# Sorted graph stages: one operand of VectorE's large operations in PSUM, and one PSUM buffer for the block sums

### Which function is being tuned?

```python
# first graph layer: attention
h_fwd = h @ W_forward.T                     # 256 -> 64
h_rev = h @ W_reverse.T
messages = h_fwd[src] * direction[:, 0:1] + h_rev[src] * direction[:, 1:2]
scores = leaky_relu(einsum('ef,hf->eh', messages, attn_forward[0]), 0.2)   # 4 heads
exp_scores = jnp.exp(scores - scores.max(axis=0, keepdims=True))
sum_exp = segment_sum(exp_scores, dst, num_segments=N)
norm = exp_scores / (sum_exp[dst] + 1e-10)
outs = [segment_sum(messages * norm[:, hd:hd + 1], dst, num_segments=N) for hd in range(H)]
...
# second graph layer
agg = segment_sum(x[src], dst, num_segments=N)
h = einsum('nf,hf->nh', x + agg, W) + b
```

### What does the change do?

In `sorted_graph`, constants and factors are copied to PSUM, and VectorE's large operations read one operand there: the iota row of the comparison that makes the one-hot matrices, the difference row of the move matrix, the edge factors, the second product, and the exponentials, which ScalarE now writes both to SBUF (for the sums) and to PSUM (for the weighting). The product of rows and factors is split into three operations and the message sum into two (scores first, messages after them). The factors of group n + 1 are copied at the end of group n. To make room, the block sums `psB` have one PSUM buffer in place of two: the matmuls of a group wait for the addition of the group before. The last two groups are taken out of the loop.

```diff
@@ -469,10 +469,18 @@
         move = [m.sb(f"move{s}", [P, W]) for s in range(2)]
         wsum = [m.sb(f"wsum{s}", [P, C]) for s in range(2)]
         psW = [m.ps(f"psW{s}", [P, 512]) for s in range(2)]
-        psB = [m.ps(f"psB{s}", [P, 2, 512]) for s in range(2)]
+        psB = m.ps("psB", [P, 2, 512])
+        psI = m.ps("psI", [P, 512])
+        iota, diff = psI[:, 0:P], psI[:, P:P + W]
         if weigh:
+            psP = m.ps("psP", [P, T, OF])
+            psE = m.ps("psE", [P, T, H])
+            at_attr, at_sc = P + W, P + W + 4 * T
+            attr = [psI[:, at_attr + 2 * T * s:at_attr + 2 * T * (s + 1)].rearrange("p (t a) -> p t a", a=2)
+                    for s in range(2)]
+            prod_sc = psI[:, at_sc:at_sc + T * H].rearrange("p (t h) -> p t h", h=H)
             val = [m.sb(f"val{s}", [P, T, C]) for s in range(2)]
-            prod = m.sb("prod", [P, T, 2, MC])
+            prod = m.sb("prod", [P, T, MC])
             msg = m.sb("msg", [P, T, MC])
             sco = m.sb("sco", [P, T, H])
         else:
@@ -491,6 +499,9 @@
         wsum_ready = m.sem("wsum_ready")
         moved = m.sem("moved")
         added = m.sem("added")
+        consts_ready = m.sem("consts_ready")
+        attr_ready = m.sem("attr_ready")
+        prod_ready = m.sem("prod_ready")
         block = stack.enter_context(nc.Block())
 
         @block.gpsimd
@@ -513,22 +524,25 @@
                 nc.vector.tensor_scalar(stage[s][:, :], gr.src[:, at(n, T)], N - 1, 0,
                                         ALU.min, ALU.max).then_inc(src_staged, 1)
 
-            def add_sums(n, s):
+            def put_attr(n, s):
+                nc.vector.tensor_copy(attr[s], weigh.attr[:, at(n, T), :]).then_inc(attr_ready, 1)
+
+            def add_sums(n):
 
                 b = dve.value_load(gr.base[0:1, at(n)], min_val=0, max_val=VB)
                 dve.wait_ge(moved, n + 1)
                 wait(dve, added, n)
                 nc.vector.tensor_tensor(ACC[:, bass.ds(b, 2), :], ACC[:, bass.ds(b, 2), :],
-                                        psB[s][:, :, 0:C], ALU.add).then_inc(added, 1)
+                                        psB[:, :, 0:C], ALU.add).then_inc(added, 1)
 
             STEPS = 3 if weigh else 0
 
-            def group(n, s):
+            def group(n, s, last_one=False):
                 link = Steps(dve, step, n * STEPS)
 
                 def mark_places():
                     wait(dve, summed, n - 1)
-                    nc.vector.tensor_tensor(hot[s][:, :, :], gr.iota[:, 0:P].unsqueeze(1).to_broadcast([P, T, P]),
+                    nc.vector.tensor_tensor(hot[s][:, :, :], iota.unsqueeze(1).to_broadcast([P, T, P]),
                                             gr.rel[:, at(n, T)].unsqueeze(2).to_broadcast([P, T, P]),
                                             ALU.is_equal).then_inc(hot_ready, 1)
 
@@ -538,39 +552,60 @@
                 put(n + 2, s)
                 if weigh:
 
-                    nc.vector.tensor_tensor(prod[:, :, :, :],
-                                            rows[s][:, :, :].rearrange("p t (a c) -> p t a c", a=2),
-                                            weigh.attr[:, at(n, T), :].unsqueeze(3).to_broadcast([P, T, 2, MC]),
+                    dve.wait_ge(attr_ready, n + 1)
+
+                    def factor(a, width):
+                        return attr[s][:, :, a:a + 1].to_broadcast([P, T, width])
+
+                    nc.vector.tensor_tensor(prod[:, :, :], rows[s][:, :, 0:MC], factor(0, MC), ALU.mult)
+                    nc.vector.tensor_tensor(psP[:, :, :], rows[s][:, :, MC:MC + OF], factor(1, OF), ALU.mult)
+                    nc.vector.tensor_tensor(prod_sc, rows[s][:, :, MC + OF:], factor(1, H),
                                             ALU.mult).then_inc(rows_used, 1)
                     mark_places()
                     dve.wait_ge(rows_used, n + 1)
                     wait(dve, val_ready, n)
-                    link(nc.vector.tensor_tensor(msg[:, :, :], prod[:, :, 0, :], prod[:, :, 1, :], ALU.add))
                     nsc = msg[:, :, OF:MC]
+                    link(nc.vector.tensor_tensor(nsc, prod[:, :, OF:MC], prod_sc, ALU.add))
                     link.mark(nc.vector.tensor_tensor(weigh.smax[:, :, :], weigh.smax[:, :, :], nsc, ALU.max))
                     link(nc.vector.scalar_tensor_tensor(sco[:, :, :], nsc, 0.2, nsc, ALU.mult, ALU.max))
                     assert link.n == STEPS
                     nc.vector.tensor_tensor(sco[:, :, :], sco[:, :, :],
                                             weigh.shift[:, :].unsqueeze(1).to_broadcast([P, T, H]),
                                             ALU.subtract).then_inc(scores_ready, 1)
+                    nc.vector.tensor_tensor(msg[:, :, 0:OF], prod[:, :, 0:OF], psP[:, :, :],
+                                            ALU.add).then_inc(prod_ready, 1)
+                    dve.wait_ge(prod_ready, n + 1)
                     dve.wait_ge(weights_ready, n + 1)
                     for hd in range(H):
                         last = nc.vector.tensor_tensor(
                             val[s][:, :, hd * OF:(hd + 1) * OF], msg[:, :, 0:OF],
-                            val[s][:, :, H * OF + hd:H * OF + hd + 1].to_broadcast([P, T, OF]), ALU.mult)
+                            psE[:, :, hd:hd + 1].to_broadcast([P, T, OF]), ALU.mult)
                     last.then_inc(val_ready, 1)
+                    if not last_one:
+                        put_attr(n + 1, 1 - s)
                 wait(dve, moved, n - 1)
-                nc.vector.tensor_scalar(move[s][:, :], gr.diff[:, :], gr.off[:, at(n)], None,
+                nc.vector.tensor_scalar(move[s][:, :], diff, gr.off[:, at(n)], None,
                                         ALU.is_equal).then_inc(move_ready, 1)
                 if not (isinstance(n, int) and n < 2):
-                    add_sums(n - 2, s)
+                    add_sums(n - 2)
 
             def body():
+                nc.vector.tensor_copy(iota, gr.iota[:, 0:P]).then_inc(consts_ready, 1)
+                nc.vector.tensor_copy(diff, gr.diff[:, :]).then_inc(consts_ready, 1)
+                dve.wait_ge(consts_ready, 2)
                 for s in range(2):
                     put(s, s)
-                pairs(dve, G1, group)
+                if weigh:
+                    put_attr(0, 0)
+                for s in range(2):
+                    group(s, s)
+                with dve.Fori(1, G1 // 2 - 1) as i:
+                    for s in range(2):
+                        group(i * 2 + s, s)
                 for n in (G1 - 2, G1 - 1):
-                    add_sums(n, n % 2)
+                    group(n, n % 2, n == G1 - 1)
+                for n in (G1 - 2, G1 - 1):
+                    add_sums(n)
 
             when(dve, flag, body)
 
@@ -585,7 +620,9 @@
                 if weigh:
                     act.wait_ge(scores_ready, n + 1)
                     wait(act, summed, n - 1)
-                    nc.scalar.activation(val[s][:, :, H * OF:C], sco[:, :, :], ACT.Exp).then_inc(weights_ready, 1)
+                    nc.scalar.activation(val[s][:, :, H * OF:C], sco[:, :, :], ACT.Exp)
+                    wait(act, val_ready, n)
+                    nc.scalar.activation(psE[:, :, :], sco[:, :, :], ACT.Exp).then_inc(weights_ready, 1)
                 if not (isinstance(n, int) and n < 1):
                     take_window(n - 1, 1 - s)
 
@@ -600,9 +637,9 @@
             def onto_blocks(n, s):
                 pe.wait_ge(wsum_ready, n + 1)
                 pe.wait_ge(move_ready, n + 1)
-                wait(pe, added, n - 1)
+                wait(pe, added, n)
                 for half in range(2):
-                    last = nc.tensor.matmul(psB[s][:, half, 0:C], move[s][:, half * P:(half + 1) * P], wsum[s][:, :],
+                    last = nc.tensor.matmul(psB[:, half, 0:C], move[s][:, half * P:(half + 1) * P], wsum[s][:, :],
                                             start=True, stop=True)
                 last.then_inc(moved, 1)
 
```

### Where does the old version spend its time?

One profiled execution on the slowest core, in us unless ns is written; L12 is line 12 of the kernel. 1 busy time (PEld: TensorE's weight loads), 2 busy tenths in 40 slices (PEclk: granted clock), 3 DMA queues, 4 the chain that ended last, 5 costly groups with the idle time before them and its releaser, 6 DMA issues. The chain is left out here.

```text
span 5737.1 us, 81430 instructions
## 1 busy us (share of the span) xinstructions
PE 4291.8 (75%) x25112; PEld 3884.7 (68%) x25112; DVE 3505.1 (61%) x6325; ACT 2134.1 (37%) x3672; POOL 2995.3 (52%) x2722
## 2 busy tenths in 40 slices
PE   3555555554999999999999998265555555489999
PEld 3444444444899999999999997144444444289999
DVE  6666666666777777777777777832222222667776
ACT  2000000002666666666666665110000000266666
POOL 1777777763655555555555553057777777000000
PEclk8888788885999999999999999688888888799999
DMA  3111111112222122222222221633333333110000
GB/s 104 50 50 50 50 50 50 50 44 93 51 56 56 50 56 56 51 54 58 53 52 53 56 56 34 210 100 97 97 97 97 97 98 97 48 56 22 18 22 16
DMA packets 182402, 365.83 MB, mean 64 GB/s; under 512 B 58802, under 2 KB 94876, under 8 KB 178140
## 3 DMA queue, kind: packets, MB, share of 16 engines
q0 software_dynamic: 99328, 177.64, 12.9%
q1 hardware_dynamic: 79180, 177.97, 8.9%
q10 hardware_dynamic: 3600, 6.56, 0.4%
HBM read 305.18 MB, written 56.79 MB: 63 GB/s over the span
## 5 line engine op out<-in xcount | busy, mean ns | idle before, releaser
L1383 POOL DMA_INDIRECT rgraph_rows<-t_src,rgraph_stage x1024 | 1195.3, 1167 | 914.2 <-DVE rgraph_val L1457 609.6
L503 POOL DMA_INDIRECT gin_rows<-t_row,gin_stage x832 | 851.7, 1024 | 497.4 <-issue 262.5
L1601 PE MATMUL rgraph_sums<-rgraph_wide,rgraph_hot 128*128 128x340 f32 x6144 | 1029.2, 323 | 57.3 <-DVE rgraph_wide L1470 50.6
L503 POOL DMA_INDIRECT att_rows<-t_msg,att_stage x832 | 896.1, 1077 | 267.8 <-issue 265.7
L1601 PEld LDWEIGHTS rgraph_sums<-rgraph_wide,rgraph_hot 128*128 128x128 f32 x6144 | 966.2, 191 | 79.4 <-DVE rgraph_wide L1470 51.6
L1470 DVE TENSOR_TENSOR rgraph_wide<-rgraph_hoth,rgraph_part 128x680 fp32r<-128x680 f32 x1024 | 830.3, 863 | 310.2 <-PE rgraph_sums L1601 286.4
L617 PE MATMUL att_psW<-att_val,att_hot 128*128 128x260 f32 x1664 | 570.7, 517 | 525.7 <-DVE att_val L558 314.8
L617 PE MATMUL gin_psW<-gin_rows,gin_hot 128*128 128x256 f32 x1664 | 563.3, 512 | 479.7 <-DMA gin_rows<-t_row,gin_stage 267.3
L617 PEld LDWEIGHTS att_psW<-att_val,att_hot 128*128 128x128 f32 x1664 | 433.5, 267 | 662.7 <-issue 566.1
L617 PEld LDWEIGHTS gin_psW<-gin_rows,gin_hot 128*128 128x128 f32 x1664 | 433.1, 267 | 609.8 <-issue 519.6
L1512 ACT ACTIVATE rgraph_hot<-rgraph_iota,rout_lo 128x384 fp32r<-128x384 f32 x1024 | 546.0, 604 | 229.8 <-PE rgraph_sums L1601 216.7
(11 more groups left out here) (265 smaller groups left out, 6235.8 us busy)
## 6 DMA issues: line engine op xcount, KB each, us to landing
rgraph_lob<-t_lo SPq DMA_DIRECT2D x128, 512.0 KB, 3.6
t_y<-rgraph_y SPq DMA_DIRECT2D x100, 256.0 KB, 2.2
addex_y<-t_y SPq DMA_DIRECT2D x25, 1024.0 KB, 5.0
rgraph_rows<-t_src,rgraph_stage POOLq DMA_INDIRECT x1024, 2.7
att_rows<-t_msg,att_stage POOLq DMA_INDIRECT x832, 2.5
gin_rows<-t_row,gin_stage POOLq DMA_INDIRECT x832, 2.8
all_X<-x_in SPq DMA_DIRECT2D x1, 6400.0 KB, 21.2
t_hT<-proj_hT SPq DMA_DIRECT2D x25, 256.0 KB, 2.0
```

Source lines behind the costliest of these rows:

```text
L503: pool.indirect_dma_start(out=rows[s][:, t, :], out_offset=None, in_=table, in_offset=bass.IndirectOffsetOnAxis(ap=stage[s][:, t:t + 1], a ...
L1383: pool.indirect_dma_start(out=rows[s][:, t, :], out_offset=None, in_=table_src, in_offset=bass.IndirectOffsetOnAxis(ap=stage[s][:, t:t + 1 ...
L1601: done = nc.tensor.matmul(sums[:, b, 0:H3 * SC], hot[:, t, b * P:(b + 1) * P], wide[c % 2][:, p, t - c * TC, :, :].rearrange("p n c -> p ( ...
```

### How fast was the old version?

| | before |
|---|---|
| median of three runs | 5750.73 us |
| profiled execution, its own time | 5738.96 us |
| span of its profile | 5737.1 us |
| granted TensorE clock, mean | 0.884 |
| busy in the span: PE, VectorE, ScalarE, GpSimd | 75%, 61%, 37%, 52% |
| attention stage, 140 to 1276 us (1136 us): busy PE, VectorE, ScalarE, GpSimd | 649.35, 725.07, 54.70, 873.02 us |
| second graph stage, 3780 to 4876 us (1096 us): the same | 637.88, 251.83, 38.80, 833.80 us |
| one gather's issue on GpSimd, attention stage: min / median / max | 941 / 947 / 1768 ns |
| the same, second graph stage | 942 / 949 / 1687 ns |

### What was expected?

GpSimd's unbroken gather issues were taken to bound both stages. The time before, less 108 us in the first stage and 62 us in the second, plus about 8 us left over, gave 5,588 us, between 5,570 and 5,640.

### Did it help?

The kernel now needs 3.2% less time.

The changed kernel takes 5565.25 us (median of four runs, 5563.04 to 5570.27) where the kernel before took 5751.39 us beside it: a ratio of 0.9683, with a 95% interval of 0.9671 to 0.9696, so 186 us or 3.2% less. The profiled execution after has a span of 5568.4 us, 168.7 us less than before.

What follows compares the result with a forecast made beforehand.

Steps and rivals of the forecast that it cites:

- what bounds the stages: Both sorted graph stages: end when GpSimd has issued its 832 gathers without a break; eight gathers set 11.0 and 10.7 us per group.
- the holding of GpSimd: Gather issues: VectorE reading two SBUF tensors shuts GpSimd out, 1.57 us an issue against 0.95; one PSUM operand nearly removes this.
- the split of the message addition: VectorE's group work: splitting products and messages and copying factors adds about 0.7 us to 7 us, and stays off the path.
- the whole 108 us of excess in the attention stage: First stage's 832 issues: (1077 - 947) ns each, 108 us, should nearly vanish with one operand in PSUM.
- 170 us of excess: Issues of both stages: 108 us in the first and 62 us in the second, nearly all to vanish.
- 8 us left to three small operations: First stage: three 32-element operations still reading SBUF twice, and the copies into PSUM, keep about 8 us.
- the medians before, 947 and 949 ns: Gather issues of first and second stage: subtracted from means of 1077 and 1024 ns to get the excess.
- the row that showed an addition from PSUM as harmless: Issue beside the addition with a PSUM operand (L521): took 0.95 us, against 1.57 beside the two-SBUF-operand comparison (L531).
- the added work stays off the path: VectorE per group: about 0.7 us added to 7 us fits the 10.0 us that eight undisturbed issues need.
- the half speed that I had named as the danger: Broadcast PSUM operands at half speed: VectorE needs about 12.5 us per first-stage group, time about 5,840 us; slower given 0.04.
- The single block buffer: Block sums: waits for an addition VectorE makes right after the values, long before TensorE finishes its eight products, so no delay.

### Why the forecast had the direction and the cause, but missed the range

The main cause of the gain is that GpSimd's gathers are no longer held up by VectorE. Both stages end when the last of 832 gathers has been issued; the time in which GpSimd was busy with these 1,664 issues fell from 1747.8 to 1571.9 us, 175.9 us less, and the span of the profiled execution by 168.7 us. An issue, the time in which GpSimd is busy starting one gather, takes about 0.945 us when nothing disturbs it. Before, some issues of nearly every group took 1.1 to 1.8 us, because a VectorE instruction that read two operands from SBUF held them to its end (397 of the 399 issues over 0.97 us end 0.81 to 0.83 us after one).

**Right: what bounds the stages, and that the holding of GpSimd, not VectorE's own work, is what could be saved.** VectorE's work per group even rose, by my estimate from 7.1 to 7.4 us (725.07 us of 1136 at 11.2 us per group before, 742.67 of 1020 at 10.1 after), and the time still fell. The operand place is shown by undoing it alone: with the operands back in SBUF, and every instruction of the change kept, the issues of the second stage went back from 945 to 1022 ns and those of the attention stage from 944 to 987, 99.3 us in all, and the kernel took 5667.94 us, 69 us below the kernel before beside it in place of 182 to 186. With only the iota row of the comparison in PSUM, in the old order of work, the second stage fell from 1024 to 946 ns. The Trainium skill ("SBUF — State Buffer", SBUF: two separate sides) says that a VectorE instruction with two SBUF inputs and a GpSimd one that reads SBUF need the same port pair, and that whichever starts first keeps it for the whole instruction. The trace agrees for single long instructions: an issue of 1.57 us, 0.62 us too long, ends its wait with the 1.22 us comparison that had begun before it, and weightings that began with an issue or up to 0.07 us after it did not hold it.

**Wrong: the split of the message addition counted as added work only.** I had put the whole 108 us of excess in the attention stage down to the operands' place. But the change also cuts the message addition in two, scores first, and with that alone, all operands in SBUF, the stage's mean issue fell from 1077 to 992 ns and the kernel by 81 us. An issue is held only by what VectorE is running about 0.13 us after the issue began, if that had begun before the issue; the first half was tested by these runs, the second is read from their traces. In some 96 of the 104 groups of the kernel before three issues met the product, the 0.72 us message addition and the first weighting, because GpSimd's regular pace brought the same three together in group after group. Moving the long addition away from that moment freed the second issue, and the third now began before the weighting. With that order in place only 820.9 - 785.3 = 35.6 us were left for the operands. This does not mean that the operands are worth just 35.6 us: under the old order they would, by the same reading, have freed all three issues and left the split nothing to gain; that was not run. Either way all excess was gone in the end, so the sum came out the same, which hid the error.

**Wrong: the size, and with it the range.** I forecast 5,588 us, and 5,570 at the least: the timed 5750.73 us, less 170 us of excess, plus 8 us left to three small operations that still read SBUF twice and to the copies into PSUM. The changed kernel took 5565.25 us. The step that failed is the saving of 162 us in that sum: two of its terms were mis-sized, and the timed gain was larger than the issues account for. The 8 us measured nothing: the mean issues after, 944 and 945 ns, leave no loss. And the medians before, 947 and 949 ns, which I took for undisturbed issues, were 3 and 4 ns too high, so that 175.9 us were saved in place of 170. With both put right the sum gives 5,575 us, still inside the range. The other 10 us, by which the timed gain of 186 us exceeds the saved issue time, stay unexplained. The pair of profiled executions does not have them (168.7 us), and work that the change does not touch differs by as much from one execution to the next: from the last gather of the first stage to the first of the second, the seven traces take 2484 to 2502 us. The median of the kernel before was 5751, 5737 and 5749 us in three sets of runs, the latter two on different chips, that of the changed kernel 5565 and 5568 us in two; no trace here shows why the former varies more. My range left 18 us below the forecast and had no term for this.

**Weaker than I read it: the row that showed an addition from PSUM as harmless.** I had taken an issue of 0.95 us beside the block-sum addition, which reads PSUM, as a sign that such an instruction does not hold GpSimd. That issue began at 4107.95 us, so its moment, 0.13 us later, was 4108.08; the addition began at 4108.13. No operation would have held it. The trace after shows it properly: 598 issues met a comparison, product, message addition or weighting with an operand in PSUM that had begun at least 0.06 us before and ran past the moment, and all of them took 0.94 to 0.96 us.

**Right: the added work stays off the path.** The comparison takes 1216 ns with a broadcast operand from PSUM (1218 before), so the half speed that I had named as the danger, with 5,840 us, did not come. The single block buffer delayed no group of the steady pace: VectorE's waits for block sums grew from 4.2 to 7.0 us in the attention stage, all at its end.

### What carries over to other kernels?

Where GpSimd issues gathers without a break, look at the longest issues against the median, and at what VectorE is running as each long one begins. One operand in PSUM for the long two-tensor instructions frees them, and it cost those instructions nothing here (the comparison 1216 ns against 1218). When both engines run at a steady pace, which instruction does the holding is set by their phase, so a mere change of order can be worth much (71 us of issue time here), and it can presumably be lost as easily; with one operand of the long instructions in PSUM, none of the 598 issues that met one was held. A range should leave room for what the untouched work differs between executions, here up to 18 us between the two stages alone.

### What was not expected?

When the message addition moved, a 0.19 us addition of 128x32 with two operands in SBUF ran at the sensitive moment and held nothing (with all operands back in SBUF, an issue at 606.20 us took 0.94 us). That does not show short instructions to be harmless: the addition began 0.04 us after the issue, and the long weightings that began so did not hold either. The cut of the second stage's comparison into eight pieces took nearly all of the excess away without PSUM (956 ns), but three issues at the start of the stage waited 0.7 to 1.0 us, up to the end of a whole row of pieces.

The move matrix is a VectorE instruction with one tensor operand, and here PSUM made it slower in one stage and not in the other. In the attention stage it took 472 ns from PSUM, against 409 before and 341 with all operands back in SBUF; in the second stage 483 from PSUM, where it had taken 499 from SBUF before. The rows are, in order, the attention stage with all operands back in SBUF, the second stage before, and the second stage after:

```profile
L587 DVE TENSOR_SCALAR att_move<-att_psI,all_off 128x256 f32<-128x256 f32 x104 | 35.5, 341 | 0.0
L563 DVE TENSOR_SCALAR gin_move<-all_diff,all_off 128x256 f32<-128x256 f32 x104 | 51.9, 499 | 0.0
L587 DVE TENSOR_SCALAR gin_move<-gin_psI,all_off 128x256 f32<-128x256 f32 x104 | 50.3, 483 | 0.0
```

The Trainium skill ("VectorE: DVE Perf Modes", Why PSUM operands drop a tier) says that an operand in PSUM takes such an instruction out of its faster mode. The trace agrees with the 472 ns against 341. In the second stage before, a single one took between 347 and 587 ns from SBUF, the long ones in the second half of an issue and ending about 1.06 us after the issue began, which looks like GpSimd holding VectorE; no run tested that. From PSUM they all took 476 to 485 ns. None of this cost time, since VectorE waits for rows anyway (264.5 us in the attention stage after).
